# Expert up products made turned, from copied weights; the mask of one score tile in four added on VectorE; start and end rearranged

### What does this kernel compute?

```python
x = x + gnn(layernorm(x), adj)
x = x + ffn(layernorm(x))

def gnn(x, adj):                       # 8 graphs of 1024 nodes, 8 heads of 16
    q, k, v = heads(x @ Wq), heads(x @ Wk), heads(x @ Wv)
    s = where(adj > 0, q @ k.T / sqrt(16), -1e9)
    return merge(softmax(s) @ v) @ Wo + bo

def ffn(x):                            # 16 experts, the best 2 per token
    probs = softmax(x @ gate_w + gate_b)
    p, e = top_k(probs, 2)
    p = p / sum(p)
    return sum(p[j] * ((silu(x @ w1[e[j]]) * (x @ w2[e[j]])) @ w3[e[j]]) for j in (0, 1))
```

### Which lines change?

The mask of the score tiles with keys 3 or 7 of the eight key tiles is turned once per half (two turnings, kept in a buffer). Those tiles come one in four, in an order worked out by a new function, and VectorE adds the turned mask to the scores in PSUM, between TensorE and ScalarE. The first pass writes its unused sums back into PSUM instead of a buffer. In the expert tiles ScalarE copies the tile's w1 and w2 to a fixed place, the up products are made with these as the stationary operand, so that the hidden values come out turned, and the turning and its copy are dropped. At the start the first graph's packs are loaded by heads in two parts and on two queues, its splitting is shared by VectorE and GpSimd, ScalarE's placing comes later, and the second graph's products are spread over the first pass. The tokens are divided into six and two graphs instead of five and three; sends, weight loads, routing steps and result loads are moved accordingly.

```diff
-SPLIT = 5
+SPLIT = 6
...
+TURNED = (3, 7)
+BY_VECTOR = 1
 NEG_AT = 55
 LEAD = (52, 54, 58, 60, 62, 63)
-ROUTE_A = 2 * SPLIT + 2
-
-SENDS = ((), range(0, 4)), (range(4, 8), range(8, 12)), (range(12, 16), range(16, 20))
-
-XRING, YRING, LOADED, UP, DOWN = 12, 28, 8, 1, 3
+ROUTE_A = 2 * SPLIT + 1
+
+SENDS = (range(0, 0), range(0, 9)), (range(9, 10), range(10, 19)), (range(19, 20), range(20, 24))
+
+XRING, YRING, LOADED, UP, DOWN = 12, 28, 8, 1, 2
...
+def score_tile(u):
+
+    step, place = u // HPG, u % HPG
+    g, s = step // TPB, step % TPB
+    j = (s + place - BY_VECTOR) % HPG
+    keys = [kt for kt in range(TPB) if kt not in TURNED]
+    for i, kt in enumerate(TURNED):
+        keys.insert(i * HPG + j, kt)
+    kt = keys[s]
+    return g * HPG + j, kt, TURNED.index(kt) if kt in TURNED else None
...
+    if n + 1 < HALVES and u in (49, 51):
+        yield "mask", 2 * (n + 1) + (u == 51)
...
     if unit == -1:
-        for graph in range(2):
-            for a in range(2):
-                yield "xT", 2 * graph + a
-            for a in range(CHUNKS if graph == 0 else 2):
-                yield "chunk", CHUNKS * graph + a
-            if graph == 0:
-                for a in range(2):
-                    yield "V", a
-    if unit == 7:
-        yield "chunk", CHUNKS + 2
-    if unit == 15:
-        yield "chunk", CHUNKS + 3
+        for a in range(2):
+            yield "xT", a
+        for a in range(CHUNKS):
+            yield "chunk", a
+        for a in range(2):
+            yield "V", a
+    if unit in (1, 3):
+        yield "xT", 2 + (unit == 3)
+    if unit in (5, 7, 11, 15):
+        yield "chunk", CHUNKS + (5, 7, 11, 15).index(unit)
     if unit in (19, 23):
         yield "V", 2 + (unit == 23)
+    if unit in (27, 29):
+        yield "mask", (unit == 29)
...
+        def load_first(eng, w):
+
+            eng.wait_ge(parts_stored[w], 16 * (CHUNKS // 2))
+            pack, blocks = (qpack, kpack)[w], (Q_BLOCKS, K_BLOCKS)[w]
+            for g, arrived in enumerate((packs_begun, packs_loaded)):
+                own = slice(g * HPG, (g + 1) * HPG)
+                for i in range(len(blocks)):
+
+                    j = i ^ w
+                    eng.dma_start(pack[j * HD:(j + 1) * HD, 0, own, :],
+                                  t.parts_dram[0, w, blocks[j]].rearrange("(h d) n -> d h n", d=HD)[:, own, :])\
+                        .then_inc(arrived, 16)
...
-            load_packs(0)
+            load_first(sp, 0)
...
+            for c in range(1, CHUNKS, 2):
+                split(pool, c)
...
-                step, j = u // HPG, u % HPG
-                h, kt = step // TPB * HPG + j, step % TPB
+                h, kt, by_vector = score_tile(u)
                 if u == 0:
                     pe.wait_ge(s1_free, order.first_through("neg", n))
                     pe.wait_ge(mask_done, QPH * (n + 1))
                 out = bank("score", n, u)
-                nc.tensor.matmul(out, kpack[0:AROWS, b2, h, kt * P:(kt + 1) * P],
-                                 qpack[0:AROWS, b2, h, hf * HALF:(hf + 1) * HALF], start=True, stop=False,
-                                 skip_group_check=True)
-                for qt in range(QPH):
+                last = nc.tensor.matmul(out, kpack[0:AROWS, b2, h, kt * P:(kt + 1) * P],
+                                        qpack[0:AROWS, b2, h, hf * HALF:(hf + 1) * HALF], start=True,
+                                        stop=by_vector is not None, skip_group_check=True)
+                for qt in range(QPH if by_vector is None else 0):
                     last = nc.tensor.matmul(out[:, qt * P:(qt + 1) * P], mask[:, mask_slot(n), qt, kt * P:(kt + 1) * P],
                                             t.identb[:, :], start=False, stop=(qt == QPH - 1), skip_group_check=True)
                 last.then_inc(ring_done, 1)
...
-                if i == 0 and n % 2 == 0:
+                if n == 0 and i == 0:
+                    pe.wait_ge(packs_begun, 16 * LOADS)
+                if n % 2 == 0 and i == (HPG if n == 0 else 0):
...
+            def turn_mask(a):
+                n, i = a // 2, a % 2
+                out = bank("mask", a)
+                pe.wait_ge(mask_done, QPH * (n + 1))
+                for qt in range(QPH):
+                    last = nc.tensor.matmul(out[:, qt * P:(qt + 1) * P],
+                                            mask[:, mask_slot(n), qt, TURNED[i] * P:(TURNED[i] + 1) * P], t.identb[:, :],
                                             start=True, stop=True)
                 last.then_inc(ring_done, 1)
...
+                pe.wait_ge(w_placed, n + 1)
                 if n > 1:
                     pe.wait_ge(hidden_done, n - 1)
-                nc.tensor.matmul(h_ps[p], xT[p], w12[:, expert[n], :], start=True, stop=True).then_inc(h_done, 1)
-
-            def turn_hidden(n):
+                for k in range(2 * KH):
+                    last = nc.tensor.matmul(h_ps[p][:, k * P:(k + 1) * P], w_up[p][:, k * P:(k + 1) * P], xT[p],
+                                            start=True, stop=True)
+                last.then_inc(h_done, 1)
+
+            def down(n):
                 p = n % 2
                 pe.wait_ge(hidden_done, n + 1)
                 if n > 1:
-                    pe.wait_ge(hT_done, n - 1)
-                for k in range(KH):
-                    last = nc.tensor.transpose(t_ps[p][:, k * P:(k + 1) * P], hidden[p][:, k * P:(k + 1) * P], t.ident[:, :])
-                last.then_inc(turned, 1)
-
-            def down(n):
-                p = n % 2
-                pe.wait_ge(hT_done, n + 1)
-                if n > 1:
                     pe.wait_ge(y_scaled, 2 * (n - 1))
                 for k in range(KH):
-                    last = nc.tensor.matmul(y_ps[p], hT[p][:, k * P:(k + 1) * P], w3_sb[:, expert[n], k, :],
+                    last = nc.tensor.matmul(y_ps[p], hidden[p][:, k * P:(k + 1) * P], w3_sb[:, expert[n], k, :],
                                             start=(k == 0), stop=(k == KH - 1))
                 last.then_inc(y_done, 1)
...
+                if score_tile(u)[2] is not None:
+
+                    act.wait_ge(mask_added, STEPS * n + u // HPG + 1)
...
+                elif stage == "mask":
+                    if a >= 4:
+
+                        act.wait_ge(mask_added, STEPS * (a // 2 - 1))
+                    dst = maskT[:, a // 2 % 2, a % 2, :]
...
-            act.wait_ge(sel_step, 4)
-            for b2 in range(2):
-                nc.scalar.activation(kpack[SROWS:AROWS, b2, :, :], sel[SROWS:AROWS, :].unsqueeze(2).broadcast_to([MROWS, H, N]),
-                                     ACT.Copy).then_inc(sel_placed, 1)
             for i in range(-1, U1):
                 for stage, a in ring_before(i):
                     beside(stage, a)
+                if i == -1:
+                    load_first(act, 1)
+                    act.wait_ge(sel_step, 4)
+                    for b2 in range(2):
+                        nc.scalar.activation(kpack[SROWS:AROWS, b2, :, :],
+                                             sel[SROWS:AROWS, :].unsqueeze(2).broadcast_to([MROWS, H, N]),
+                                             ACT.Copy).then_inc(sel_placed, 1)
...
+            def copy_weights(n):
+
+                p = n % 2
+                if n > 1:
+                    act.wait_ge(h_done, n - 1)
+                nc.scalar.activation(w_up[p], w12[:, expert[n], :], ACT.Copy).then_inc(w_placed, 1)
+
             def gate_up(n):
                 p = n % 2
                 act.wait_ge(h_done, n + 1)
                 if n > 1:
-                    act.wait_ge(hidden_done, n - 1)
-                nc.scalar.activation(silu[p], h_ps[p][:, 0:HID], ACT.Silu).then_inc(silu_done, 1)
-
-            def copy_hidden(n):
-                p = n % 2
-                act.wait_ge(turned, n + 1)
-                if n > 1:
                     act.wait_ge(y_done, n - 1)
-                nc.scalar.activation(hT[p], t_ps[p], ACT.Copy).then_inc(hT_done, 1)
+                nc.scalar.activation(hidden[p], h_ps[p][:, 0:HID], ACT.Silu).then_inc(silu_done, 1)
...
-                if k >= 2:
-
-                    dve.wait_ge(s1_free, k - 1)
                 t.alone(dve)
-                nc.vector.tensor_tensor_reduce(out=dump[:, k % 2, :], in0=s1_ps[:, k % S1_SLOTS, :],
+                nc.vector.tensor_tensor_reduce(out=s1_ps[:, k % S1_SLOTS, :], in0=s1_ps[:, k % S1_SLOTS, :],
                                                in1=mask[:, mask_slot(n), qt, :], scale=1.0, scalar=-3e38,
                                                op0=ALU.add, op1=ALU.max, accum_out=rowmax[:, n % 2, qt, h:h + 1])\
                     .then_inc(s1_free, 1)
+
+            def add_mask(n, u):
+
+                h, kt, i = score_tile(u)
+                k = order.ring["score", n, u]
+                if u == BY_VECTOR:
+                    dve.wait_ge(drained, order.through("mask", 2 * n + 1))
+                dve.wait_ge(ring_done, k + 1)
```

(140 more changed lines are left out.)

32 lines of the change are left out of this document (13 added, 19 removed).

### What did one profiled run look like?

One profiled execution on the slowest core, in us unless ns is written; L12 is line 12 of the kernel. 1 busy time (PEld: TensorE's weight loads), 2 busy tenths in 40 slices (PEclk: granted clock), 3 DMA queues, 4 the chain that ended last, 5 costly groups with the idle time before them and its releaser, 6 DMA issues.

```text
span 1539.8 us, 30020 instructions
## 1 busy us (share of the span) xinstructions
PE 1391.0 (90%) x10472; PEld 763.2 (50%) x10472; DVE 932.1 (61%) x2260; ACT 843.5 (55%) x1712; POOL 779.9 (51%) x694
## 2 busy tenths in 40 slices
PE   3369999999999999999999999999798899989873
PEld 2024555455555545554555555445454566656552
DVE  5287857776676667667665867796520355434443
ACT  5005666566566656665665666566465465545331
POOL 5341571375337236543733553344677467777742
PEclk8569999999999999999999999999999899999997
DMA  4889117112711621180153118005242433323544
GB/s 137 147 289 231 56 66 96 59 57 67 118 36 56 92 74 56 49 136 35 50 90 83 42 63 118 28 28 191 81 117 68 128 97 83 92 79 87 171 142 134
DMA packets 132835, 147.49 MB, mean 96 GB/s; under 512 B 13202, under 2 KB 99873, under 8 KB 132688
## 3 DMA queue, kind: packets, MB, share of 16 engines
q1 hardware_dynamic: 123472, 128.63, 35.4%
q0 software_dynamic: 9216, 16.94, 3.3%
HBM read 96.98 MB, written 50.63 MB: 96 GB/s over the span
## 4 chain that ended last, share of the span: by engine, by line
PE 68%; DMA 10%; POOL 8%; issue 6%; DVE 4%; SPq 3%; ACT 2%; POOLq 0%; DVEq 0%; ACTq 0%
PE st_ps L778 13%; PE pv_ps L796 13%; PE st_ps L782 12%; PE s_ps L809 12%; PE s_ps L970 6%; DMA adj_in<-in_adj_dram 5%; PE st_ps L987 3%; DMA ytok_dram<-room 3%; POOL xs_dram L666 2%; POOL room L624 2%; DVE dump L1151 2%; PE st_ps L874 2%; PE s_ps L978 1%; DMA room<-ytok_dram 1%; POOL ytok_dram L728 1%
## 5 line engine op out<-in xcount | busy, mean ns | idle before, releaser
L1151 DVE CUSTOM_DVE_ANT_0 dump<-s_ps,room 128x1024 bf16<-128x1024 f32 x512 | 621.6, 1223 | 302.2 <-PE s_ps L809 223.8
L1024 ACT ACTIVATE hold<-st_ps 128x512 f32<-128x512 f32 x1024 | 579.2, 597 | 357.7 <-PE st_ps L782 357.7
L624 POOL TENSOR_SCALAR room<-adj_in 128x1024 bf16<-128x1024 int32 x64 | 232.3, 3630 | 450.7 <-issue 245.1
L782 PEld LDWEIGHTS st_ps<-identb,room 128*128 128x128 bf16 x4096 | 319.2, 98 | 176.9 <-issue 14.4
L782 PE MATMUL st_ps<-identb,room 128*128 128x128 bf16 x4096 | 400.4, 220 | 0.0
L778 PE MATMUL st_ps<-room 120*128 120x512 bf16 x1024 | 396.1, 387 | 2.5 <-issue 2.5
L809 PE MATMUL s_ps<-room 96*128 96x512 bf16 x1024 | 319.3, 395 | 55.8 <-DVE rowmax L1151 31.4
L796 PE MATMUL pv_ps<-hold 128*32 128x512 f32 x2048 | 276.1, 606 | 0.0
L778 PEld LDWEIGHTS st_ps<-room 120*128 120x128 bf16 x1024 | 99.5, 97 | 265.8 <-ACT hold L1024 189.0
L728 POOL DMA_INDIRECT ytok_dram<-room x160 | 157.2, 982 | 90.9 <-issue 40.1
L970 PE MATMUL s_ps<-room 128*128 x320 | 178.5, 640 | 3.9 <-DVE room L1391 1.6
(11 more groups left out here) (142 smaller groups left out, 1150.7 us busy)
## 6 DMA issues: line engine op xcount, KB each, us to landing
adj_in<-in_adj_dram SPq DMA_DIRECT2D x64, 512.0 KB, 3.6
room<-parts_dram SPq DMA_DIRECT2D x96, 256.0 KB, 14.8
parts_dram<-area SPq DMA_DIRECT2D x32, 384.0 KB, 2.6
hold<-xs_dram SPq DMA_DIRECT2D x160, 65.0 KB, 1.8
room<-ytok_dram SPq DMA_DIRECT2D x32, 256.0 KB, 3.3
xs_dram<-wide SPq DMA_DIRECT2D x1, 6240.0 KB, 19.2
adj_in<-xn_dram SPq DMA_DIRECT2D x40, 128.0 KB
xs_dram<-wide SPq DMA_DIRECT2D x1, 4160.0 KB, 30.2
```

What stands on the lines that cost most here:

```text
L624: nc.gpsimd.tensor_scalar(mask[:, mask_slot(n), q, :], adj_in[:, tile % ADJ_RING, :], 0.0, MASKED, ALU.is_le, ALU.mult).then_inc(mask_done, 1)
L782: last = nc.tensor.matmul(out[:, qt * P:(qt + 1) * P], mask[:, mask_slot(n), qt, kt * P:(kt + 1) * P], t.identb[:, :], start=False, stop=( ...
L1024: nc.scalar.activation(probs[:, u % P_RING, :], src, ACT.Exp, scale=SCALE).then_inc(drained, 1)
L1151: nc.vector.tensor_tensor_reduce(out=dump[:, k % 2, :], in0=s1_ps[:, k % S1_SLOTS, :], in1=mask[:, mask_slot(n), qt, :], scale=1.0, scalar ...
```

### How fast was the old version?

| | |
|---|---|
| time, median of 3 runs | 1537.15 us (1530.29 to 1538.3) |
| the profiled execution | 1541.53 us, its span 1539.8 us |
| busy over the span | PE 1391.0 (90%), VectorE 932.1 (61%), ScalarE 843.5 (55%), GpSimd 779.9 (51%) |
| 0 to 38 us | PE 12.51, VectorE 22.79, ScalarE 20.87, GpSimd 20.71 |
| 38 to 62 us | PE 2.27, VectorE 0.00, ScalarE 1.19, GpSimd 0.00 |
| 100 to 800 us | PE 684.10, VectorE 485.34, ScalarE 423.03, GpSimd 322.09; granted clock 0.98 |
| 1300 to 1400 us (experts) | PE 95.82, VectorE 40.48, ScalarE 50.74, GpSimd 75.54; granted clock 0.97 |
| 1500 to 1540 us | PE 15.69, VectorE 15.81, ScalarE 8.63, GpSimd 11.64 |

### What was predicted before the run?

TensorE was taken to bound the long middle, busy 684.1 of 700 us. Gains of 36 us in attention, 40 in experts, 16 at the head and 4 at the tail sum to 96 us: 1441 us, range 1405 to 1485.

### What happened to the run time?

Change in run time: +0.94%.

The changed kernel takes 1547.92 us (median of 4 runs, 1546.87 to 1548.91) against 1533.72 us before (4 runs, 1528.4 to 1538.3): ratio 1.0094, 95% interval 1.0053 to 1.0134. It is slower by about 0.9%.

The account below looks back on a forecast made before the run.

Parts of the forecast that it names:

- strongest counter-case: Attention: VectorE falls behind in the ring of three banks, 4.6 us per four tiles, 1554 us in all; slower had 0.05.
- about 3.6 us per four tiles against 4.0 us of TensorE: Attention: score, first pass, VectorE's 1.3 us, add 0.65 us, exponential 0.6 us, bank free; this turn stays under TensorE's time.
- Statistics and placements ahead of an add will cost some of it.: Attention: VectorE's other operations queued before an add reduce the gain, leaving 36 us won.
- 36 us counted as won in attention: Attention: what remains of 52 us off TensorE after statistics and placements ahead of adds cost some.
- 52 us off TensorE: Attention: 256 tiles lose their mask matmuls at 0.23 us each, 59 us, less 7 us for turning masks.
- The turnings: Attention: 32 turnings of masks on TensorE cost about as much each as the mask work dropped per tile, 7 us.
- Experts, 40 us forecast: Expert tiles: TensorE full at about 1.95 us each, the turning disappears, about 0.25 us saved on each of 160.
- 1.05 was forecast: Expert tiles: the up product as eight passes of 128 columns at 0.13 us takes 1.05 us, against 1.11 us.
- Start and end, 16 and 4 us forecast: Head: placing leaves the chain, splitting shared, loads on two queues, 16 us; tail: four halves to add, not six, 4 us.
- 650 ns counted from half a pass: Attention: VectorE's mask add over 512 columns costs half of a 1224 ns pass, put at 0.65 us in the circle.

### Why was the prediction wrong?

The forecast was 1441 us; 1547.92 us was measured, slower by 0.9% where faster was said. One step failed, the price of the new circle of waits in attention, and it outweighs the rest.

**Main cause.** VectorE's add of the mask stands between TensorE's scores and ScalarE's exponential, in a ring of three PSUM banks, and it was placed at the tile where VectorE comes to it behind a first pass. That closes a circle over three engines, and attention goes at its pace: 1129.5 us against 1077.3 before. With every mask back on TensorE, no turnings, and all else as changed, attention took 1062.6 us and the kernel 1481.71 us (0.9703 of before); with the same adds at the third instead of the second of four tiles, 1054.8 us and 1476.91 us (0.9672). So turnings and adds at the second tile cost 66.9 us, and the rest of the change won 14.7 us in attention. The work on VectorE was the same with the add at the second and at the third tile, 1096.8 and 1093.4 us, so neither its amount nor the mask's move as such is the cause, but where the add waits. The forecast had named it as its strongest counter-case, VectorE falling behind in the ring of banks, at 1554 us, and had given slower a chance of 0.05: the mechanism was seen and its price misjudged. That 1554 us came near is partly luck: it put 77 us on attention, where 52.2 us came, and kept 60 us won elsewhere, where 45.2 us were (with 2.0 us lost between attention and experts).

**The step that failed: a circle of "about 3.6 us per four tiles against 4.0 us of TensorE".** Both sides were off. The circle measured 3.86 us: 0.65 us from the exponential to the next score matmul, 1.24 us for that and the first pass, 1.14 us for VectorE's pass, 0.83 us for the add to the next exponential. The forecast had 0.6 us for the exponential, 1.05 us left for score and first pass, 1.3 us for the pass and 0.65 us for the add, so it was short by 0.19 us at score and first pass and by 0.18 us at the add, and 0.16 us long at the pass. TensorE's 4.0 us was a mean over all tiles, with the transposes and projections that share the banks. Four tiles with nothing beside them took 3.74 us before, and 3.52 us of TensorE where the circle was open. So there was never slack of 0.4 us: the circle was the longer one by 0.34 us, and over all steps of the halves 2 to 12 a step was 0.32 us shorter in the mean with the add at the third tile.

**"Statistics and placements ahead of an add will cost some of it."** They cost far more, because in a closed circle each guest in the banks and each small operation on VectorE lengthens the turn. Medians over the halves 2 to 12, in us, a step being the distance between every fourth exponential's start:

| step of a half | before | as changed | all on TensorE | add at third tile |
|---|---|---|---|---|
| 8th, even half, nothing beside it | 3.74 | 4.01 | 3.74 | 3.53 |
| 4th, odd half, turning of tokens | 4.18 | 5.35 | 4.18 | 4.84 |
| 9th, odd half, a product | 4.60 | 5.41 | 4.60 | 4.49 |
| 13th and 14th, even half: normalised rows, two masks, logits | 3.74, 3.93 | 5.53, 5.58 | 4.18, 4.79 | 4.58, 4.56 |

The 11th and 12th step of an even half, also with nothing beside them, took 3.87 us as changed. Before, the rows and logits of the last line stood in earlier steps. With the masks turned but not added the last line reads 4.82, 4.79. Odd halves, which prepare another graph, went from 67.9 us to 74.1 us; even ones, at 68.4 to 68.7 us, stayed about where they had been (67.5 to 70.1 us). Against all masks on TensorE, each even half lost some 3 us, each odd one 5 us and the routing half 16 us.

**The routing half was not counted at all.** The routing of six graphs now runs in one half (that of five ran over two), in operations between the adds. That half took 89.5 us; with its adds given back to TensorE 75.1 us, with all masks on TensorE 73.5 us. In the kernel after, VectorE's rows in that half:

```profile
1059.87 0.73 DVE L1221 TENSOR_TENSOR st_ps<-st_ps,maskT 128x512 f32<-128x512 f32 x1
...
1060.51 2.59 DVE L1342 TENSOR_TENSOR_SCAN area<-area 128x768 f32<-128x768 f32 x1
...
1063.32 1.23 DVE L1208 CUSTOM_DVE_ANT_0 s_ps<-s_ps,room 128x1024 f32<-128x1024 f32 x1 [0.21 <-DVE area L1342]
...
1064.46 0.95 DVE L1344 TENSOR_TENSOR area<-area 128x768 f32<-128x768 f32 x1
...
1065.63 1.23 DVE L1208 CUSTOM_DVE_ANT_0 s_ps<-s_ps,room 128x1024 f32<-128x1024 f32 x1 [0.22 <-DVE area L1344]
...
1066.79 0.73 DVE L1221 TENSOR_TENSOR st_ps<-st_ps,maskT 128x512 f32<-128x512 f32 x1
```

Between two adds stand a scan of 2.59 us, two passes and an operation of 0.95 us: 6.92 us from add to add, and the next bank waits for all of it.

**36 us counted as won in attention, out of 52 us off TensorE.** Even with the circle open the mask's move is worth little: 1062.6 us with all masks on TensorE, 1054.8 us with adds at the third tile, 7.8 us. A clean step falls by 0.2 us there (3.74 to 3.53), but steps with guests and the routing half (73.5 to 79.9 us) give it back. The turnings were sized well, 7 us forecast, 6.6 us measured. What the rearrangement does to attention was missed: with all masks on TensorE it is 14.7 us shorter than before. In the 10th step of the even halves, 7.17 us in the median before and 3.74 us then, VectorE's statistics waited for GpSimd's rows, with the first passes queued behind them, and TensorE and ScalarE waited in turn:

```profile
419.28 0.87 DVE L1211 BATCH_NORM_STATS2 stats<-x 128x6 f32<-128x128 f32 x4 [5.25 <-POOL x L636]
...
421.34 0.60 PE L809 MATMUL s_ps<-room 96*128 96x512 bf16 x2 [3.04 <-DVE rowmax L1151]
...
422.76 0.60 ACT L1024 ACTIVATE hold<-st_ps 128x512 f32<-128x512 f32 x1 [3.82 <-PE st_ps L782]
```

The change issues these statistics five tiles later: VectorE's wait there fell from 57.1 us in eight waits to 6.3 us in one.

**Experts, 40 us forecast, 32.7 us measured: near, but mostly by another way.** The forecast took 0.25 us off each of 160 tiles, since the turning, 0.40 us by record, disappears. Its 1.95 us per tile for a full TensorE was the mean of the stage, waits included: the median distance from tile to tile was 1.69 us, and it fell only to 1.63 us, some 9 us in all. TensorE's rows over one tile before, and over one after:

```profile
1320.25 0.38 PE L978 MATMUL s_ps<-ident,room 128*128 128x128 f32 x2
1320.47 1.08 PE L970 MATMUL s_ps<-room 128*128 x2
1321.38 0.27 PE L963 MATMUL st_ps<-ident,hold 128*128 128x128 f32 x1
1321.49 0.61 PE L987 MATMUL st_ps<-room 128*128 x4
1321.94 0.38 PE L978 MATMUL s_ps<-ident,room 128*128 128x128 f32 x2
```
```profile
1394.38 1.16 PE L1021 MATMUL s_ps<-room 128*128 128x128 f32 x8
1395.38 0.27 PE L1012 MATMUL st_ps<-ident,hold 128*128 128x128 f32 x1
1395.48 0.61 PE L1031 MATMUL st_ps<-room 128*128 x4
1396.01 1.16 PE L1021 MATMUL s_ps<-room 128*128 128x128 f32 x8
```

From start to start the turning (L978) took 0.22 us, the rest of its record lay under the next instruction; eight up passes of 128 columns take 1.00 us where two of 512 took 0.91, and the down product (L987, L1031) 0.53 us where it took 0.45. Over many tiles the records say the same of the up product:

```profile
L1021 PE MATMUL s_ps<-room 128*128 128x128 f32 x1112 | 159.6, 286 | 2.0 <-ACT room L1163 0.8 <-issue 0.6
...
L1172 ACT ACTIVATE room<-room 128x512 f32 x140 | 88.5, 632 | 0.0
```

159.6/139 = 1.15 us per tile (1.05 was forecast, 1.11 it had been); ScalarE's copy (L1172) stays hidden. The other 23 us or so are tiles that wait less: what the tiles took above the median fell from 42.0 to 18.4 us in sum. VectorE scales and adds the experts' results in the same queue as the products that TensorE waits for, and its waits for DMA in this stage fell from 34.1 us (25.0 and 9.1) to 10.9 us. Before, from 1201 to 1513 us, and after, from 1245 to 1525 us:

```profile
L1398 DVE TENSOR_SCALAR room<-st_ps,hold 128x128 f32<-128x128 f32 x157 | 53.7, 342 | 9.1 <-DMA ytok_dram<-room 9.1
...
L1410 DVE TENSOR_TENSOR x<-x,room 128x512 f32<-128x512 f32 x10 | 6.9, 692 | 25.0 <-DMA room<-ytok_dram 25.0
```
```profile
L1478 DVE TENSOR_TENSOR x<-x,room 128x512 f32<-128x512 f32 x12 | 8.3, 693 | 11.0 <-DMA room<-ytok_dram 10.9
```

Which of the moved sends, loads and steps shortened these waits was not separated.

**Start and end, 16 and 4 us forecast: 9.8 and 4.7 us.** VectorE's first pass over a tile started at 50.3 us instead of 64.7, 14.4 us earlier, close to the forecast; the 32 of them then took 46.5 us instead of 41.8 from the first's start to the last's, with the second graph's products spread among them.

### What carries over to other kernels?

An operation that goes between a producer and the release of a buffer must be priced as a circle: follow one buffer from release to release over all the engines, with what each engine has queued ahead, and compare that with the busiest engine's time in steps with nothing else in them, not with a mean over all steps. If the circle is the longer one, move the operation to a neighbouring place in the queues first: here one constant was worth 4.2% of the kernel, more than the mask's move itself. A busy share of 71% on VectorE said nothing of this. Nor does a new wait on ScalarE by itself: the exponentials waited 379.7 us for the add, and still 256.6 us with the add one tile later, in a kernel faster than before. What told was the wait of the engine that should be full: TensorE's score matmuls stood idle 104.7 us in all, 93.6 of them for exponentials, where they had 2.5 us before, and 34.9 us (19.2 for exponentials) with the add one tile later. And price what TensorE drops from start to start, not by the length of its records: the turning that was dropped was 0.40 us by record and 0.22 us in the stream.

### What did the runs show of the hardware?

The add over 128 x 512, PSUM and a bf16 mask into PSUM, took 730 ns in the median of the changed kernel and 700 ns at the third place, against the 650 ns counted from half a pass. The Trainium skill, VectorE: DVE Perf Modes, section on the TRN2 errata, gives (N + 151) / 0.96 ns for an add of two float32 tensors; an estimate by it, for N = 512, is 691 ns, and the trace, with one operand in bf16, agrees within 6%.

VectorE took its operations in the order given, though the added tile's scores were long there: its score matmul is one of the two from 1142.67 us on (0.59 us together), and the add started at 1144.16 us, when the pass ahead of it was through. The Trainium skill, PSUM — Partial Sum Buffer, section Engine vs sequencer instructions, says that VectorE's queue is strictly first in, first out; the trace agrees.

TensorE's bubble of 0.28 us came again in turn after turn, each time until ScalarE freed a bank. The Trainium skill, Perfetto Trace Analysis, section Optimization Strategy, says that a gap that repeats on the engine that should be saturated can mean too few buffers. The trace agrees that the bank was what TensorE waited for, but the same three banks were enough once the add stood one tile later.

Where the first pass wrote its sums made no difference to its length, 1231 ns into PSUM in float32 and 1223 ns into SBUF in bf16. Two passes in a row, however, started 1.13 us apart in the changed kernel (1021.80 and 1022.93 us), and 1.32 us apart before (519.33 and 520.65 us). The change both moved the output and dropped a wait of the pass for an earlier one; the two weren't separated.
